# Reordering a four-block kernel: weight halves split at other places, one block's last pair ahead of the first routing, the page blanks stored by another queue

## The edit

It alters orders and one queue; no arithmetic is different. ScalarE's eight high halves go from 3, 3, 2 in stages 1, 2, 3 to 4, 1, 3, and the four of stage 1 stand ahead of that stage's gelu. The routing of pair 0 moves out of stage 3 to behind the last pair's part of block 0 and the start of its block 1, on TensorE, VectorE and ScalarE alike. Twelve low-half units instead of nine are issued ahead of the output bias's matmuls. GpSimd makes its late constants ahead of the first pair's work, and SyncE issues the store of the blanks behind the loads of the expert weights.

```diff
-HIGH_AT = {1: (0, 1, 2), 2: (3, 4, 5), 3: (6, 7)}
+HIGH_AT = {1: (0, 1, 2, 3), 2: (4,), 3: (5, 6, 7)}
@@ SyncE
             for c in range(2 * C):
                 sp.dma_start(wraw[:, c, :, :], d["expert_weights"][c, :, :, :]).then_inc(S(f"w2_in{c}"), 16)
+            sp.wait_ge(S("blank"), 3)
+            sp.dma_start(paged.rearrange("(j p) w -> p j w", p=P), blank[:, :, :]).then_inc(S("paged"), 16)
@@ GpSimd
             def late_constants():
-                pool.wait_ge(S("blank"), 3)
-                pool.dma_start(paged.rearrange("(j p) w -> p j w", p=P), blank[:, :, :]).then_inc(S("paged"), 16)
-
+                pool.wait_ge(S("ident_in"), 16)
...
                 if s == 0:
                     with_bias(0)
+                    late_constants()
...
-                if s == 0:
-                    late_constants()
@@ ScalarE
-                if nr is not None:
-                    row_high(nr)
-                    gates(nr)
+                if s == 1:
+                    for c in HIGH_AT[1]:
+                        split_high(c)
                 if n2 is not None:
                     block2_scale(n2)
                 if s + 1 < NP:
                     block0_gelu(2 * s + 2)
                     block0_gelu(2 * s + 3)
-                if n0 is not None:
+                if s < NP - 1:
                     block1_mixed(n0)
-                for c in HIGH_AT.get(s, ()):
-                    split_high(c)
                 if n1 is not None:
                     block2_norm(n1)
+                if s == 2:
+                    for c in HIGH_AT[2]:
+                        split_high(c)
                 if n2 is not None:
                     block2_style(n2)
+            row_high(0)
+            gates(0)
+            for c in HIGH_AT[3][:1]:
+                split_high(c)
+            block1_mixed(3)
+            for c in HIGH_AT[3][1:]:
+                split_high(c)
...
             block2_scale(2)
-            split_low(0, 1)
+            split_low(0, 2)
             row_high(1)
...
@@ TensorE
-                if nr is not None:
-                    route_logits(nr)
                 if n1 is not None:
                     block1_step(n1)
                 if n2 is not None:
                     block2_turn(n2)
                 if nr is not None:
-                    route_places(nr)
+                    block1_turn(3)
+                    route_logits(nr)
...
-            block1_turn(3)
+            low_halves(0, 1)
             block1_mixed(3)
-            low_halves(0, 1)
+            low_halves(1, 2)
+            block1_step(3)
+            route_places(0)
             block2_turn(2)
-            block1_step(3)
             route_logits(1)
-            low_halves(1, 2)
+            low_halves(2, 3)
             route_places(1)
-            low_halves(2, 3)
+            low_halves(3, 4)
             block2_turn(3)
             route_logits(2)
-            low_halves(3, 4)
+            low_halves(4, 5)
             route_places(2)
-            low_halves(4, 6)
+            low_halves(5, 7)
             route_logits(3)
-            low_halves(6, 7)
+            low_halves(7, 8)
             route_places(3)
             adapter_parts()
-            low_halves(7, 9)
+            low_halves(8, 9)
             pe.wait_ge(S("cnt"), 1)
             mm(page_ps, cnt[:, 0:1], ident).then_inc(S("page_ps"), 1)
+            low_halves(9, 11)
...
                 t.transpose(bank[4][0:B * E2, 0:P], share[:, 2, :, :].rearrange("p b e -> p (b e)"), ident).then_inc(S("share_ps"), 1)
+                low_halves(11, 12)
                 pe.wait_ge(S("shareT"), 1)
...
             output_bias()
-            low_halves(9, 4 * C)
+            low_halves(12, 4 * C)
@@ VectorE
-                if nr is not None:
-                    route_choose(nr)
                 if s == 0:
                     low_triangle()
                 if n0 is not None:
                     block0_norm(n0)
-                if nr is not None:
-                    row_low(nr)
-                    row_gate(nr)
-                if n1 is not None:
+                if n1 is not None and s < NP - 1:
                     block1_update(n1)
                 if s == 0:
                     grid_copy()
                 if n0 is not None:
                     block1_turned(n0)
+                if s == NP - 1:
+                    block1_update(n1)
                 if n2 is not None:
                     block2_moments(n2)
                 if nr is not None:
-                    route_slots(nr)
+                    route_choose(nr)
...
+            route_rest(0)
             block2_moments(2)
```

More of the change, by code:

```diff
@@ L573, in _ @@
             block2_norm(3)
-            split_low(1, 3)
+            split_low(2, 4)
             block2_scale(3)
             row_high(2)
-            split_low(3, 4)
+            split_low(4, 5)
             gates(2)
             block2_style(3)
-            split_low(4, 6)
+            split_low(5, 8)
             row_high(3)
-            split_low(6, 7)
+            split_low(8, 9)
             gates(3)
-            split_low(7, 4 * C)
+            split_low(9, 4 * C)
             act.wait_ge(S("scattered"), 16 * 2 * B)
```

## The program it belongs to

```python
x = _L0_cond_ref(x, itok_B_0_7, ...)    # gelu(x @ Wi[e] + bi[e]) @ Wo[e] + bo[e] + x, then layernorm
x = _L1_cond_ref(x, ..., condB_dt)      # f + dt * (stencils of A*f and B*f), maximum with 0
x = _L2_cond_ref(x, itok_B_6_14, ...)
    h = layernorm(x) * ln_g + ln_b; h = (h - mean over tokens) / std over tokens; h = h * gamma + beta
    probs = softmax(h_flat @ router_w); gates, idx = top_k(probs, 2); gates = gates / gates.sum(-1)
    hid = relu(einsum('nd,edf->nef', h_flat, exp_w1) + exp_b1)
    eout = einsum('nef,efd->ned', hid, exp_w2) + exp_b2
    y = einsum('ned,ne->nd', eout, combine); x = x + y
x = _L3_cond_ref(x, itok_B_0_15, ...)   # gelu(x @ down + b) @ expert @ up + residual, then layernorm
```

## Where the time went without the edit

| what | before |
|---|---|
| median of three runs | 156.85 us (156.59 to 157.05) |
| profiled execution, its own time | 156.62 us |
| span of its trace | 154.8 us |
| TensorE / VectorE / ScalarE / GpSimd busy | 117.2 / 93.9 / 68.6 / 76.2 us |
| mean granted TensorE clock | 0.917 |
| granted clock 78 to 95 us, 95 to 131 us | 0.80, 1.00 |
| high halves on ScalarE | three at 32.45 us, three at 40.76 us, two at 52.84 us |
| TensorE low halves as issued before | 9 ahead of the count of pages, 7 behind the output bias |
| pages in TensorE | 94.5 to about 131 us |

### One profiled run, no edit

How to read it: one execution, slowest core, us unless ns; L and a number is a source line. 1 busy time by engine, 2 the same in 40 slices (tenths; PEclk the granted TensorE clock), 3 DMA queues, 4 the chain that set the end, 5 groups by cost and what they waited for, 6 DMA issues and landing times.

```text
span 154.8 us, 3052 instructions
## 1 busy us (share of the span) xinstructions
PE 117.2 (76%) x986; PEld 88.0 (57%) x986; DVE 93.9 (61%) x356; ACT 68.6 (44%) x153; POOL 76.2 (49%) x112
## 2 busy tenths in 40 slices
PE   0498779898629765869839999799999998968700
PEld 0277769887529462423312445699989986624400
DVE  3750065598627769984763003887888785166992
ACT  3009551477861582935210353556465555005420
POOL 8101019888614348677773000157787877400460
PEclk9999999999965999977995599999999999999955
DMA  2998999999960001101111399011010111181013
GB/s 45 344 317 321 407 397 402 405 337 296 122 98 0 0 0 37 34 17 52 56 52 34 72 185 138 5 53 37 35 55 34 54 52 38 51 236 35 0 34 102
DMA packets 20864, 19.31 MB, mean 125 GB/s; under 512 B 11313, under 2 KB 17618, under 8 KB 20850
## 3 DMA queue, kind: packets, MB, share of 16 engines
q1 hardware_dynamic: 14130, 13.60, 30.8%
q0 software_dynamic: 1632, 4.11, 7.9%
q10 hardware_dynamic: 5088, 1.43, 4.1%
HBM read 12.99 MB, written 4.63 MB: 114 GB/s over the span
## 4 chain that ended last, share of the span: by engine, by line
PE 34%; DVE 28%; issue 10%; DMA 9%; ACT 8%; POOL 7%; SPq 2%; DVEq 1%; POOLq 0%
PE bank L642 32%; DVE sb_tX L1254 5%; DVE sb_hlo L1259 5%; DMA sb_gb<-in_layer_rows 4%; ACT sb_w_high L528 4%; DVE sb_stats L1037 2%; DMA sb_gb<-returned 2%; POOL sb_rstd L344 2%; DMA returned<-sb_w,sb_page_ends 1%; POOL sb_tX L380 1%; DMA sb_idx_raw<-in_itok_B 1%; DVE sb_mv L1040 1%; DVE sb_idx_t L974 1%; POOL paged L387 1%; ACT sb_hTs L514 1%
## 5 line engine op out<-in xcount | busy, mean ns | idle before, releaser
L446 POOL DMA_INDIRECT returned<-sb_w,sb_page_ends x23 | 26.1, 1134 | 24.6 <-ACT sb_w L599 19.1
L1254 DVE SCALAR_TENSOR_TENSOR sb_tX<-bank,sb_side 128x512 f32<-128x512 f32 x23 | 15.9, 691 | 15.9 <-PE bank L642 15.4
L344 POOL TENSOR_TENSOR sb_rstd<-sb_veps,sb_minus_half 128x2 f32<-128x2 f32 x16 | 11.4, 710 | 25.6 <-DVE sb_veps L1044 25.5
L593 ACT ACTIVATE sb_hhi<-sb_tX 128x512 f16<-128x512 f32 x23 | 14.5, 631 | 15.4 <-DVE sb_tX L1254 15.3
L642 PE MATMUL bank<-sb_wraw,sb_ident_split 128*128 128x512 f32 x32 | 20.3, 723 | 0.0
L642 PE MATMUL bank<-sb_w_high,sb_hhi 128*128 x92 | 16.8, 221 | 3.1 <-DVE sb_hlo L1259 3.1
L642 PE MATMUL bank<-sb_page_room,sb_w_high 128*128 128x128 f16 x184 | 17.7, 219 | 0.3 <-ACT sb_w_low L566 0.3
L566 ACT ACTIVATE sb_w_low<-bank 128x512 f16<-128x512 f32 x16 | 9.4, 594 | 18.5 <-PE bank L642 18.5
L403 POOL DMA_INDIRECT paged<-sb_rows,sb_slots x14 | 13.9, 993 | 5.5 <-issue 3.6
L642 PE MATMUL bank<-sb_w_low,sb_hhi 128*128 x92 | 16.6, 219 | 0.0
L642 PE MATMUL bank<-sb_w_high,sb_hlo 128*128 x92 | 16.6, 220 | 0.0
(11 more groups left out here) (185 smaller groups left out, 255.2 us busy)
## 6 DMA issues: line engine op xcount, KB each, us to landing
sb_w<-in_layer_weights SPq DMA_DIRECT2D x8, 514.0 KB, 6.0
sb_wraw<-in_expert_weights SPq DMA_DIRECT2D x8, 512.0 KB, 11.1
sb_gb<-in_layer_rows SPq DMA_DIRECT2D x8, 192.0 KB, 6.4
paged<-sb_page_room POOLq DMA_DIRECT2D x1, 1495.0 KB, 17.1
sb_x_tok<-in_x SPq DMA_DIRECT2D x4, 128.0 KB, 4.5
sb_gb<-returned SPq DMA_DIRECT2D x2, 256.0 KB, 4.1
sb_gb<-returned ACTq DMA_DIRECT2D x2, 256.0 KB, 4.5
out<-sb_f SPq DMA_DIRECT2D x4, 128.0 KB, 1.9
```

Source lines behind the costliest of these rows:

```text
L344: g.tensor_tensor(rstd[:, which, two], veps[:, which, two], minus_half[:, :], ALU.pow).then_inc(S(f"rstd{which}"), 1)
L446: g.indirect_dma_start(returned, bass.IndirectOffsetOnAxis(ap=page_ends[:, j, 0:1], axis=0), yrow[:, j, :], None).then_inc(S("returned"), 16)
L593: a.activation(hhi[:, j % DEEP, :, :], hid[:, j % DEEP, :, :], ACT.Relu).then_inc(S("hhi"), 1)
L1254: done(v.scalar_tensor_tensor(hid[:, j % DEEP, :, :], up_ps[j % DEEP][:, :].rearrange("p (c n) -> p c n", c=C), 1.0 / SPLIT, bias.unsqueez ...
```

## On the chip

New time over old: 1.033, so slower.

| | before | changed |
|---|---|---|
| median | 156.72 us (155.56 to 157.05, four runs) | 162.07 us (160.99 to 165.87, four runs) |
| ratio | 1 | 1.033 (95% interval 1.022 to 1.044) |
| span of the trace | 154.8 us | 164.1 us |
| mean granted TensorE clock | 0.917 | 0.869 |

The kernel became 3.3% slower. The ratio and its interval are from the fast runs alone, as some executions of one and the same kernel come out a few per cent longer. The profiled execution of the changed kernel (165.87 us) is the longest of its four, 2.9 us above the next, so its trace is read here for where the waits stand; what they are worth in time is taken from the runs.

What follows compares the result with a forecast made beforehand. The path ahead of the pages was taken to bind, at block 0's last pair and at TensorE's late low halves. 5 - 1 + 3 = 7 us off 156.85 gave 149.9 us, range 146.8 to 154.5.

Steps and rivals of the forecast that it cites:

- The last f 5 us earlier: Block 0's last pair: with pair 0's routing out of VectorE's way, its output f comes at 43 us, 5 us earlier.
- The routings and scatters follow most of that: Behind the last f: routings, scatters and transposes keep the 5 us gain, less about 1 us for low halves ahead.
- Low halves into TensorE's waits, 3 us: TensorE before the first page: three late low-half units move into its waits, up to 4.8 us, of which 3 taken.
- Blanks on another queue: GpSimd, ahead of the last f: the blanks' issue leaves its queue; no size of its own was given.
- The strongest way to the other side: Late weights hold block 0 up 3 us or more, low halves delay routings: 158.5 us, held unlikely; slower had chance 0.07.

## Afterwards

### Why the prediction was wrong: three works on ScalarE stood behind others that wait

The forecast was 149.9 us, 7 us faster; measured were 162.07 us, 5.3 us slower than before. The main cause of the slowdown is the place of one copy of 0.37 us on ScalarE, the last pair's mixed product `m` of block 1. Its input was ready at 51.5 us, but in ScalarE's order it stood behind a norm that waited 4.28 us for GpSimd, a style, pair 0's rows and gates and a high half, and it started at 57.04 us. TensorE waited 5.0 us for it, with the places of all routings behind it in its own order. With this copy alone moved ahead of the norm the kernel took 154.91 us, 7.2 us less, and 1.3 us less than the kernel before beside it (156.25 us). By the traces the copy's late place costs 5.4 us: from the last pair's output f of block 0 to the slots of pair 0 it took 15.8 to 16.0 us in three kernels with the copy late, and 10.5 us in four with it early.

Traced point by point, the profiled spans differ by 9.3 us (154.8 and 164.1 us; the changed kernel's is its longest execution), and the stages add up to it: the last f came 0.4 us later; from there to pair 0's slots it took 15.9 instead of 8.5 us, 7.4 us more; from there to pair 3's slots 23.3 instead of 19.9 us, 3.4 us more; from there to the first page 14.6 instead of 18.2 us, 3.7 us less; and the pages and the end 1.7 us more (rounded).

- **The last f 5 us earlier: right in its mechanism, too large in its size.** The prediction put the cost of four high halves ahead of the third pair's gelu at 2 us, taking from the first load's landing that they would follow each other. In the profiled execution they landed apart: ScalarE waited 2.06 us for the first and 1.76 us for the third, 4.3 us in all, and the gelu started at 32.34 instead of 29.03 us. TensorE had next to nothing to do from 29 to 34 us and ran the next 4 us at a granted clock of 0.50 of full speed, 1.2 GHz, so that the third pair's f came at 40.52 instead of 35.61 us, and the last one at 48.23 instead of 47.83 us. Part of that is this one execution: in three other kernels with the same order up to there, the gelu started at 30.76 to 31.82 us and the last f came at 43.94 to 46.50 us, 1.3 to 3.9 us earlier than before. With two of the four high halves moved behind pair 0's norm, where ScalarE waited 3.6 us, the last f came at 41.29 us, 6.5 us ahead of the kernel before.
- **"The routings and scatters follow most of that": this is the step that failed.** The sum carried the gain at f straight on to the routings and took off 1 us. It didn't follow, on each in-order engine, what stands ahead of each small work that another engine needs. From the last f to pair 0's slots it took 7.4 us more than before, where the sum had 1 us. The copy of `m` makes 5.4 us of them; 2.0 us stay with the copy early, when pair 0's places stand behind two low halves and block 1's step. Two small works had been put behind waits: the copy of `m`, and pair 3's gates, 0.20 us of ScalarE, behind a low half for which ScalarE waited 3.19 us, with VectorE waiting as long. With the gates alone moved ahead of that low half the kernel took 157.42 us, 4.7 us less. The Trainium skill, page "PSUM — Partial Sum Buffer", section "Engine vs sequencer instructions", calls the queues of ScalarE, VectorE and GpSimd strict FIFO (first in, first out) and says that matmuls keep their program order; the trace agrees, with the copy of `m` at 57.04 us, its input there from 51.5 us, behind a norm whose own input came at 53.23 us.
- **Low halves into TensorE's waits, 3 us: borne out by the stage.** From pair 3's slots to the first page it took 3.7 us less, and 5.0 us less with the three works on ScalarE put elsewhere (13.2 instead of 18.2 us). No run moved the low halves alone, so that this is theirs is argued from the order. It is a gain at the end of a chain that had meanwhile become 11.2 us later.
- **Blanks on another queue: right in the trace, not told by the time.** With the three works put elsewhere, giving the store back to GpSimd made the last f 1.6 us later and the start of the last stage 1.2 us; the kernel took 148.72 us against 148.81 us.
- **The strongest way to the other side: the direction was named, the mechanism only in part.** It said that late weights would hold block 0 up by 3 us or more and the low halves would delay each routing. Late weights and a held-up block 0 were real, but with two of the high halves behind pair 0's norm and nothing else altered the kernel took 159.60 us, still 1.4% slower than before (interval 0.4 to 2.4%); the scatters ended late for the copy and the gates.

The clock made the longest waits dearer. After the 5.0 us wait for `m`, block 1's step took 4.4 us at a granted clock of 0.50; without the wait the same matmuls took 2.3 us. The Trainium skill, page "TensorE: Matmul & The Clock Gate", section "What's actually happening", says that the throttled level is the default and that activity releases it; both stretches at 0.50 here follow stretches in which TensorE worked 0.40 us in 5.0 and 0.57 us in 5.5, which agrees. Not each wait was followed by the lower level: in kernels with the same order, where TensorE waited 2.6 and 3.0 us for the third gelu instead of 5.0 us, it ran at a granted clock of 1.00 behind it.

With all three works put elsewhere in ScalarE's order (the copy ahead of the norm, the gates ahead of the low half, two high halves behind pair 0's norm) the kernel took 148.81 us (147.27 to 150.72). This is close to the forecast of 149.9 us, but of another kernel than the one forecast, and in part by luck, as its terms don't match one by one: in the trace the last f came 6.4 us earlier and not 5, 2.0 us were lost on the way to pair 0's slots and not 1, and 5.0 us gained ahead of the first page and not 3. The stages that the change aimed at held the gain; three places in ScalarE's order turned it into a loss. Singly the three bring 7.2, 4.7 and 2.5 us, 14.3 in all, and together 13.3 us. The last one is the least certain: with `m` and the gates early and only the load wait left, the kernel took 154.51 us, 5.7 us more than with all three, while in the traces the two are 2.1 us apart at the start of the last stage. How much of the 5.7 us is the load wait, and how much the clock of the last stage, stays open.

### What to carry to other kernels

When works are reordered on in-order engines, list for each small work that another engine needs what stands ahead of it in its own engine's order and when that gets its inputs; here a copy of 0.4 us behind a work that waits 4 us cost 5 us on the engine that needed it, and held up all that stands behind that. Fill an idle piece only with work whose input is there when the piece begins: read the landing time of every load, not of the first and an average spacing. Price a long wait of TensorE with what it does next at half clock as well: here that came behind waits of 5.0 us, and not behind those of 2.6 and 3.0 us for the third gelu.

### What the runs showed of the hardware that was not expected

The last stage, from the first of its additions of a returned row to the end, has the same instructions in all eight kernels, and took from 16.2 to 19.5 us in their profiled executions: 16.3 us in the kernel before (granted clock 0.74), 17.7 us in the changed one (0.66), 19.3 us with the copy and the gates early (0.57), 19.5 us with two high halves later (0.56), 16.3 us with all three edits (0.74), and yet 17.8 us with the blanks back on GpSimd (0.74). Each kernel was profiled once, so the traces don't tell whether its order or the single execution decides this. A difference of under 3 us between two spans can be this stage alone, and has to be read from points of the traces ahead of it.

The same holds ahead of the last f. In four kernels with the same order up to it, the third gelu started within 1.6 us (30.76 to 32.34 us) and the last f came within 4.3 us (43.94 to 48.23 us): TensorE's granted clock in the four us from 34 us was 1.00 in two of them, 0.72 in one and 0.50 in the one with the latest gelu.

A small load behind the blanks' store waited long at its issue. One of SyncE's eight loads of the adapter's weights, 4 KB each, took 14.1 us to issue in the changed kernel, and 13.4 to 14.1 us in the five others that store the blanks from SyncE; with the store back on GpSimd the longest took 0.34 us. Nothing that the trace shows waited for it.
